# Summing two step outputs on GpSimd before the fold of layer 2, in a three-layer interaction tower

## Chip, cores and metric

One Trainium2 chip, one core. The metric is the device time of one execution in microseconds, median over several runs.

## Reference

32 embedding tables are looked up for 2048 samples (16 numbers per table), and the result `e` goes through three interaction layers and a small dense tower:

```python
x0 = xk = e                                   # (2048, 32, 16)
for W in (W0, W1, W2):                        # W: (32, 32 or 64, 64)
    xk = relu(einsum('bmd,bhd,mhk->bkd', x0, xk, W))
    outs.append(sum(xk, axis=2))              # (2048, 64) each
h = concat(outs + [dense_ctx], axis=1)        # (2048, 208)
h = relu(h @ W_top1 + b_top1)                 # 512
h = relu(h @ W_top2 + b_top2)                 # 256
y = h @ W_top3                                # (2048, 1)
```

The sum over the 16 embedding dimensions (axis 2) is what this document calls the fold. All is float32.

## The kernel before, in words

The batch is cut into 16 blocks of 128 samples. A block holds 16 x 128 = 2048 columns (dimension by sample) and is worked in two steps of 1024 columns, so there are 32 steps; block c has steps 2c and 2c+1. For every step each layer is one *group*: layer 0 has one *unit* of 5 tiles, layers 1 and 2 have two units (g = 0 and 1) of 8 tiles each. A tile is a product of a rotated copy of x0 (`rot`) with the replicated previous output (`x_rep`, copied by ScalarE into the PSUM buffer `x_ps`), 128 x 1024, and TensorE contracts it with two matmuls of 512 columns into the two 64-row halves of `acc`. VectorE makes most products, two tiles to an instruction, into a ring of three buffers `zv` (L408). GpSimd makes 13 of a block's tiles into a ring of four, `zp` (L344), and between them issues the table gathers (L331). SyncE issues all other loads in a fixed order; `load_x_rep` (L242) reads a group's output `x_sb` back as the next layer's replicated input.

The order of groups is written out in `group_order` (L40): for t = 0, 1, ...: layer 1 of step t+1, layer 0 of step t+2, layer 2 of step t. All engines walk through the units in that order, each in its own program order, and meet at counting semaphores.

Around the change:

- When a group's last matmul is done, ScalarE moves `acc` to `xs[layer][s % 2]` with a Relu (`evacuate`, L441, counter `evacuated`), two steps later overwriting it; it therefore waits until the fold of the block has read it.
- The dense tower works a block in five small stages that share one PSUM bank `top_ps`, in the order of `top_order` (L106): before the change fold2 of block c-1, fold01 of block c (layers 0 and 1), then h1, h2 and y of block c-1. Each stage is a handful of matmuls on TensorE, ended by an increment of `top_written`, and a ScalarE copy out of the bank (`fold01_out`, `fold2_out`, `h1_out`, ...), ended by an increment of `top_read`. Stage number `TURN[...]` starts only when `top_read` has reached that number, that is, when all earlier stages have been copied out.
- On TensorE the stages are put into the stream of the big matmuls just ahead of the last VectorE product of a unit (L617 to L640). `top_fold2` (L563) has 8 matmuls of 128 columns: two steps' outputs by four dimensions each, all into the same 64 rows.
- On ScalarE, iteration n of the loop over units first fills `x_ps` for unit n+1 (`fill`, L428, which for layers 1 and 2 waits for the `x_rep` load), then evacuates, then does the copies out.

```python
for n, (layer, s, g) in enumerate(UNITS):
    ...
        fill(n + 1)
    if g == 0 and n > 1:
        evacuate(*GROUPS[GROUP[layer, s] - 1])
    ...
    if (layer, g) == (2, 1) and s % 2 == 0:
        fold01_out(s // 2)
```

Of the kernel before, what the change touches and what calls it, by code (L numbers as in the profile page):

```python
# [5 lines left out]
BATCH, FIELDS, DIM, HID = 2048, 32, 16, 64  # L6
P = 128
BLOCK = P
BLOCKS = BATCH // BLOCK
BANK = 512  # L10
STEP = 2 * BANK
COLS = DIM * BLOCK
STEPS = BATCH * DIM // STEP
STEPS_PER_BLOCK = STEPS // BLOCKS
GROUP_D = BANK // BLOCK
# [35 lines left out]
GROUP = {key: n for n, key in enumerate(GROUPS)}  # L51
# [54 lines left out]
def top_order():  # L106

    order = []
    for c in range(BLOCKS + 1):
        if c > 0:  # L110
            order.append(("fold2", c - 1))
        if c < BLOCKS:
            order.append(("fold01", c))
        if c > 0:
            order += [("h1", c - 1), ("h2", c - 1), ("y", c - 1)]
    return order


TURN = {key: n for n, key in enumerate(top_order())}


def build(nc, dense_t, ids, tables, w0a, w0b, w1, w2, w_top1, b_top1, w_top2, b_top2, w_top3, out):
    F32, I32 = mybir.dt.float32, mybir.dt.int32
    ALU, ACT = mybir.AluOpType, mybir.ActivationFunctionType
# [7 lines left out]
    with ctx:  # L132
        def sb(name, shape, dt=F32):
            return ctx.enter_context(nc.sbuf_tensor(name, shape, dt))
# [4 lines left out]
        def sem(name):  # L139
            return ctx.enter_context(nc.semaphore(name))  # L140

        ident = sb("ident", [P, P])
        fold = sb("fold", [P, HID])
# [15 lines left out]
        x_rep = [sb("x1_rep", [P, HALVES, STEP]), sb("x2_rep", [P, HALVES, STEP])]  # L159

        xs = [[sb(f"x{n + 1}_sb{h}", [P, BANK]) for h in range(2)] for n in range(3)]
        zv = sb("zv", [P, RING, 2, STEP])
        zp = sb("zp", [P, POOL_RING, STEP])

# [8 lines left out]
        top_ps = pb("top_ps", [P, TOP1 // P, BLOCK])  # L173
# [12 lines left out]
        x_ps_ready = sem("x_ps_ready")  # L186
        zv_ready, zp_ready = sem("zv_ready"), sem("zp_ready")
        zv_used, zp_used = sem("zv_used"), sem("zp_used")
        evacuated = sem("evacuated")
        dense_in = [sem("dense_even_in"), sem("dense_odd_in")]  # L190
        top_written, top_read = sem("top_written"), sem("top_read")
        y_ready, out_written = sem("y_ready"), sem("out_written")
# [135 lines left out]
        @block.gpsimd  # L328
        def _(pool):
            def gather(b, f, done):  # L330
                nc.gpsimd.indirect_dma_start(emb[b % 2][:, f, :], None, tables[f],  # L331
                                             bass.IndirectOffsetOnAxis(ap=idx[b % 2][:, f:f + 1], axis=0)
                                             ).then_inc(done, 16)

            def product(layer, s, g, i):
                n = POOLED[layer, s, g] + i
                j = pool_tiles(layer, s, g)[i]
                if i == 0:
                    pool.wait_ge(x_rep_in[layer - 1][g], 32 * (s + 1))
                if READERS[s, j][1][0] == n:  # L340
                    pool.wait_ge(rot_in[s % SETS][j], 16 * (s // SETS + 1))
                if n >= POOL_RING:
                    pool.wait_ge(zp_used, n + 1 - POOL_RING)
                nc.gpsimd.tensor_tensor(out=zp[:, n % POOL_RING, :], in0=rot[s % SETS][:, j, :],  # L344
                                        in1=x_rep[layer - 1][:, g, :], op=ALU.mult).then_inc(zp_ready, 1)

            def next_gather(n):

                b, f = 2 + n // FIELDS, n % FIELDS
                if f == 0:  # L350
                    if b == 2:
                        pool.wait_ge(first_transposed, FIELD_GROUPS)
                    else:
                        pool.wait_ge(transposed, b - 2)
                    pool.wait_ge(idx_in[b % 2], 16 * loads(b))
                gather(b, f, gathered[b % 2])

            nc.gpsimd.memset(ident[:, :], 0.0).then_inc(ident_ready, 1)
            nc.gpsimd.memset(fold[:, :], 0.0).then_inc(fold_ready, 1)
            pool.wait_ge(ident_ready, 1)  # L360
            nc.gpsimd.affine_select(out=ident[:, :], in_=ident[:, :], compare_op=ALU.not_equal, fill=1.0, base=0,
                                    pattern=[[-1, P]], channel_multiplier=1).then_inc(ident_ready, 1)
            pool.wait_ge(idx_in[0], 16)
            for f in range(FIELDS):
                gather(0, f, first_gathered[f // FIELD_GROUP])
            for n, base in enumerate((0, -HID)):
                pool.wait_ge(fold_ready, n + 1)
                nc.gpsimd.affine_select(out=fold[:, :], in_=fold[:, :], compare_op=ALU.not_equal, fill=1.0, base=base,
                                        pattern=[[-1, HID]], channel_multiplier=1).then_inc(fold_ready, 1)
            pool.wait_ge(idx_in[1], 16)  # L370
            for f in range(FIELDS):
                gather(1, f, gathered[1])

            n = 0
            while n < EARLY:
                next_gather(n)
                n += 1
            for layer, s, g in UNITS[UNIT[1, 1, 0]:]:
                if layer == 0:
                    continue  # L380

                products = len(pool_tiles(layer, s, g))
                due = n
                for i in range(products):
                    product(layer, s, g, i)
                    due += PER_UNIT // products
                    while n < min(due, (BLOCKS - 2) * FIELDS):
                        next_gather(n)
                        n += 1
                if products == 0:  # L390
                    for _ in range(PER_UNIT):
                        next_gather(n)
                        n += 1

        @block.vector
        def _(dve):
# [24 lines left out]
        def _(act):  # L421
# [26 lines left out]
            def fold01_out(c):  # L448
                act.wait_ge(top_written, TURN["fold01", c] + 1)
                nc.scalar.activation(top_z[c % 2][:, 0, :], top_ps[:, 0, :], ACT.Copy).then_inc(top_read, 1)  # L450

            def fold2_out(c):
                act.wait_ge(top_written, TURN["fold2", c] + 1)
                nc.scalar.activation(top_z[c % 2][0:HID, 1, :], top_ps[0:HID, 2, :], ACT.Copy).then_inc(top_read, 1)
# [25 lines left out]
            for n, (layer, s, g) in enumerate(UNITS):  # L480

                if n == 1:
                    evacuate(0, 0)
                if n + 1 < len(UNITS):
# [3 lines that stand above are left out]
                if (layer, g) == (1, 0) and s >= 5 and s % 2 == 1:  # L488
                    y_out((s - 5) // 2)
                if (layer, s, g) == (1, 0, 1):  # L490
                    copy_x0t(1)
                if (layer, g) == (2, 0) and s % 2 == 1 and s + 3 < STEPS:
                    copy_x0t((s + 3) // 2)
                if layer == 0 and s % 2 == 0 and s >= 4:
                    fold2_out(s // 2 - 2)
                if layer == 0 and s % 2 == 1 and s >= 5:
                    h1_out((s - 5) // 2)
                if (layer, s, g) == (2, STEPS - 2, 0):
                    fold2_out(BLOCKS - 2)
                if (layer, g) == (2, 1) and s % 2 == 0:  # L500
                    fold01_out(s // 2)
                if (layer, g) == (2, 1) and s % 2 == 1 and s >= 3:
                    if s == STEPS - 1:
                        h1_out(BLOCKS - 2)
                    h2_out((s - 3) // 2)
# [8 lines left out]
        def _(pe):  # L514
# [46 lines left out]
                ins.then_inc(top_written, 1)  # L561

            def top_fold2(c):  # L563
                pe.wait_ge(evacuated, GROUP[2, 2 * c + 1] + 1)
                pe.wait_ge(top_read, TURN["fold2", c])
                for h in range(2):
                    for d in range(GROUP_D):
                        ins = nc.tensor.matmul(top_ps[0:HID, 2, :], fold[:, :],  # L568
                                               xs[2][h][:, d * BLOCK:(d + 1) * BLOCK],
                                               start=(h == 0 and d == 0), stop=(h == 1 and d == GROUP_D - 1))  # L570
                ins.then_inc(top_written, 1)

            def top_h1_mm(c):
# [32 lines left out]
            for layer, s, g in UNITS:  # L606
# [14 lines left out]
                if layer == 0 and s % 2 == 1 and 3 <= s < STEPS - 1:  # L621
                    transpose((s + 1) // 2)
                if (layer, g) == (1, 1):
                    if s % 2 == 1 and s >= 3:
                        top_fold2((s - 3) // 2)
                    elif s >= 4 and s % 2 == 0:
                        top_h1_mm((s - 4) // 2)
                if (layer, g) == (2, 0):
                    if s == STEPS - 2:
                        top_fold01(BLOCKS - 1)  # L630
                    elif s == STEPS - 1:
                        top_h1_mm(BLOCKS - 2)
                    elif s % 2 == 1 and s >= 3:
                        top_h2_mm((s - 3) // 2)
# [50 lines left out]
```

## Time and profile before

| | before |
|---|---|
| time, median of 3 runs | 1247.42 us (1247.13 to 1248.85) |
| profiled execution, own time | 1246.43 us |
| its span | 1244.6 us |
| TensorE matmul busy | 1173.0 us (94%), 6144 records |
| VectorE busy | 1100.1 us (88%) |
| GpSimd busy | 966.7 us (78%) |
| ScalarE busy | 265.1 us (21%) |
| mean granted TensorE clock | 0.999 of full speed |

The profiler shows each float32 matmul as two records. Matmuls are pipelined, and the end of a record is modelled, so that the next record starts before the one ahead has ended. The time between two starts is what a matmul costs; the length shown is not. PE is TensorE, PEld its weight loads, DVE VectorE, ACT ScalarE, POOL GpSimd, SPq the DMA issues of SyncE. A name after an arrow in brackets is what ended the idle time ahead of an instruction.

### The profile page before, as it was taken

The numbers are of one execution on the slowest core, as the hardware profiler recorded it, in microseconds if no ns is written. First come the engines' busy times: TensorE is split into PE (matmuls) and PEld (weight loads), VectorE is DVE, ScalarE is ACT, GpSimd is POOL, SyncE is SP. The second block draws the span as 40 slices with busy tenths as digits, with TensorE's granted clock in tenths as the row PEclk, the third lists the DMA queues.
The fourth block names the chain that finished last, engine by engine and source line by source line (L and its number), as shares of the span: only waits on it lengthen the run. The fifth ranks groups of instructions, "written<-read, shape, count | busy, mean of one in ns | idle before, by whom it ended". The sixth has DMA issues, their size and how long they took to land.

```text
span 1244.6 us, 15726 instructions
## 1 busy us (share of the span) xinstructions
PE 1173.0 (94%) x6144; PEld 595.0 (48%) x6144; DVE 1100.1 (88%) x534; ACT 265.1 (21%) x420; POOL 966.7 (78%) x721
## 2 busy tenths in 40 slices
PE   0189999999999999999999999999999999999998
PEld 0023346364554636455463645546364554636454
DVE  0199999998999999899999989999998999999993
ACT  0021222222222122222212222221222222122211
POOL 7777888888788887888888887887878888644430
PEclk9999999999999999999999999999999999999999
DMA  3587677765667776566677656677765666766410
GB/s 91 150 261 236 196 225 224 211 201 155 198 197 215 223 194 205 165 202 192 219 223 204 203 159 195 194 220 223 204 205 145 205 195 221 221 194 212 120 35 1
DMA packets 116554, 234.49 MB, mean 188 GB/s; under 512 B 20768, under 2 KB 46384, under 8 KB 116480
## 3 DMA queue, kind: packets, MB, share of 16 engines
q1 hardware_dynamic: 100064, 229.26, 56.8%
q0 software_dynamic: 16384, 4.23, 5.4%
q8 instruction: 48, 0.79, 0.3%
q14 instruction: 26, 0.21, 0.1%
q10 hardware_dynamic: 32, 0.01, 0.0%
HBM read 157.91 MB, written 8.40 MB: 134 GB/s over the span
## 4 chain that ended last, share of the span: by engine, by line
PE 87%; POOL 5%; DVE 3%; issue 2%; DMA 2%; SPq 1%; ACT 0%; ACTq 0%; POOLq 0%; DVEq 0%
PE acc L528 76%; DVE zv L408 3%; POOL emb_even L331 3%; PE top_ps L587 3%; POOL emb_odd L331 2%; PE top_ps L568 2%; PE top_ps L558 2%; PE top_ps L577 1%; PE top_ps L579 1%; DMA x_rep<-x_sb 1%; PE top_ps L594 1%; PE pt L523 1%; DMA emb_odd<-tbl,idx_odd 0%; SPq L238 0%; DMA x_rows<-x0t_odd 0%
## 5 line engine op out<-in xcount | busy, mean ns | idle before, releaser
L408 DVE TENSOR_TENSOR zv<-x_ps,rot 128x2048 f32<-128x2048 f32 (+1 forms) x533 | 1099.6, 2120 | 112.8 <-PE acc L528 61.3
L528 PE MATMUL acc<-zv,w_sb 128*64 128x512 f32 x3296 | 776.7, 594 | 3.6 <-DVE zv L408 3.4
L344 POOL TENSOR_TENSOR zp<-rot,x_rep 128x1024 f32<-128x1024 f32 x200 | 475.6, 2381 | 112.2 <-DMA x_rep<-x_sb 100.7
L528 PEld LDWEIGHTS acc<-zv,w_sb 128*64 128x64 f32 x3296 | 321.8, 137 | 362.2 <-issue 229.3
L331 POOL DMA_INDIRECT emb_even<-tbl,idx_even x256 | 244.8, 956 | 66.7 <-issue 63.7
L331 POOL DMA_INDIRECT emb_odd<-tbl,idx_odd x256 | 245.0, 957 | 65.0 <-issue 63.2
L439 ACT ACTIVATE x_ps<-x_rep 128x1024 f32<-128x1024 f32 x128 | 132.2, 1033 | 500.0 <-DVE zv L408 334.5
L528 PE MATMUL acc<-zp,w_sb 128*64 128x512 f32 x800 | 221.9, 592 | 2.0 <-POOL zp L344 2.0
L528 PE MATMUL acc<-zv,w 128*64 128x512 f32 x640 | 156.8, 607 | 16.9 <-DVE zv L408 16.9
L528 PEld LDWEIGHTS acc<-zp,w_sb 128*64 128x64 f32 x800 | 84.6, 137 | 89.5 <-issue 52.4
L445 ACT ACTIVATE x_sb<-acc 128x512 f32<-128x512 f32 x96 | 57.4, 597 | 294.8 <-PE acc L528 294.1
L528 PEld LDWEIGHTS acc<-zv,w 128*64 128x64 f32 x640 | 60.4, 139 | 83.0 <-issue 56.9
L439 ACT ACTIVATE x_ps<-quad 128x1024 f32<-128x1024 f32 x32 | 32.9, 1029 | 102.3 <-DVE zv L408 85.6
L604 PE MATMUL pt<-ident,emb_even 128*128 128x128 f32 x4 | 1.9, 469 | 42.5 <-DMA emb_even<-tbl,idx_even 42.5
L587 PEld LDWEIGHTS top_ps<-top_h,wt 128*128 128x128 f32 x256 | 29.8, 191 | 13.6 <-issue 12.2
L558 PEld LDWEIGHTS top_ps<-x_sb,fold 128*64 128x64 f32 x512 | 32.9, 136 | 5.8 <-issue 1.2
L587 PE MATMUL top_ps<-top_h,wt 128*128 128x128 f32 x256 | 32.8, 281 | 1.2 <-ACT top_h L459 1.2
L568 PEld LDWEIGHTS top_ps<-x_sb,fold 128*64 128x64 f32 x256 | 28.8, 137 | 10.5 <-issue 8.7
L558 PE MATMUL top_ps<-x_sb,fold 128*64 128x128 f32 x512 | 33.0, 273 | 0.3 <-issue 0.3
L568 PE MATMUL top_ps<-x_sb,fold 128*64 128x128 f32 x256 | 30.6, 273 | 1.6 <-ACT x_sb L445 1.6
L604 PEld LDWEIGHTS pt<-ident,emb_even 128*128 128x128 f32 x4 | 0.7, 183 | 43.3 <-DMA emb_even<-tbl,idx_even 29.1
L459 ACT ACTIVATE top_h<-top_ps,bt 128x128 f32<-128x128 f32 x64 | 18.2, 373 | 8.7 <-PE top_ps L579 8.7
(33 smaller groups left out, 155.2 us busy)
## 6 DMA issues: line engine op xcount, KB each, us to landing
rot<-x_rows SPq DMA_DIRECT2D x256, 512.0 KB, 9.2
x_rep<-x_sb SPq DMA_DIRECT2D x256, 256.0 KB, 4.9
quad<-x_rows SPq DMA_DIRECT2D x32, 512.0 KB, 5.3
emb_even<-tbl,idx_even POOLq DMA_INDIRECT x256, 2.3
emb_odd<-tbl,idx_odd POOLq DMA_INDIRECT x256
x_rows<-x0t_odd SPq DMA_DIRECT2D x16, 256.0 KB
x_rows<-x0t_even SPq DMA_DIRECT2D x14, 256.0 KB, 4.7
w_sb<-w SPq DMA_DIRECT2D x2, 512.0 KB, 5.0
```

Source lines behind the costliest of these rows:

```text
L331: nc.gpsimd.indirect_dma_start(emb[b % 2][:, f, :], None, tables[f], bass.IndirectOffsetOnAxis(ap=idx[b % 2][:, f:f + 1], axis=0)).then_in ...
L344: nc.gpsimd.tensor_tensor(out=zp[:, n % POOL_RING, :], in0=rot[s % SETS][:, j, :], in1=x_rep[layer - 1][:, g, :], op=ALU.mult).then_inc(zp ...
L408: nc.vector.tensor_tensor(out=zv[:, n % RING, 0:tiles, :], in0=bass.AP(x_ps[unit % 2], 0, [[STEP, P], [0, tiles], [1, STEP]]), in1=rot[s % ...
L439: nc.scalar.activation(x_ps[unit % 2][:, :], src, ACT.Copy).then_inc(x_ps_ready, 1)
L445: nc.scalar.activation(xs[layer][s % 2][:, :], acc[GROUP[layer, s] % 2][:, :], ACT.Relu).then_inc(evacuated, 1)
L459: ins = nc.scalar.activation(top_h1[:, t, :], top_ps[:, t, :], ACT.Relu, bias=bt1[:, t:t + 1])
L523: ins = nc.tensor.transpose(pt[:, g, :], by_group[:, g, :], ident[:, :])
L528: ins = nc.tensor.matmul(acc[bank][HID * ab:HID * ab + HID, :], weights, z[:, ab * BANK:(ab + 1) * BANK], start=first, stop=last)
L558: ins = nc.tensor.matmul(top_ps[HID * layer:HID * layer + HID, 0, :], fold[:, :], xs[layer][h][:, d * BLOCK:(d + 1) * BLOCK], start=(h == ...
L568: ins = nc.tensor.matmul(top_ps[0:HID, 2, :], fold[:, :], xs[2][h][:, d * BLOCK:(d + 1) * BLOCK], start=(h == 0 and d == 0), stop=(h == 1 ...
L577: nc.tensor.matmul(top_ps[:, t, :], wt1[:, 0, t * P:(t + 1) * P], top_z[c % 2][:, 0, :], start=True, stop=False)
L587: ins = nc.tensor.matmul(top_ps[:, u, :], wt2[:, t, u * P:(u + 1) * P], top_h1[:, t, :], start=(t == 0), stop=(t == TOP1 // P - 1))
```

## The change

GpSimd adds the layer-2 outputs of a block's two steps into a new buffer `x3_sum` (128 x 512), once per block, and `top_fold2` takes 4 matmuls of that sum where it took 8 of the two parts. The stage also moves: on TensorE from unit (layer 1, odd step, g = 1) to unit (layer 2, even step, g = 0), which comes two groups later; in `top_order` from ahead of fold01 of the next block to behind it; on ScalarE `fold2_out` from layer 0's even step to right behind `fold01_out`. In the diff, `sum_x3` and its calls are GpSimd's, the `fold2_out` calls ScalarE's, and `top_fold2` and its calls TensorE's.

```diff
     for c in range(BLOCKS + 1):
-        if c > 0:
-            order.append(("fold2", c - 1))
         if c < BLOCKS:
             order.append(("fold01", c))
         if c > 0:
+            order.append(("fold2", c - 1))
             order += [("h1", c - 1), ("h2", c - 1), ("y", c - 1)]
...
+            def sum_x3(c):
+
+                pool.wait_ge(evacuated, GROUP[2, 2 * c + 1] + 1)
+                if c > 0:
+                    pool.wait_ge(top_written, TURN["fold2", c - 1] + 1)
+                nc.gpsimd.tensor_tensor(out=x3_sum[:, :], in0=xs[2][0][:, :], in1=xs[2][1][:, :], op=ALU.add
+                                        ).then_inc(x3_summed, 1)
...
+                if (layer, g) == (1, 1) and s % 2 == 1 and s >= 3:
+                    sum_x3((s - 3) // 2)
+            sum_x3(BLOCKS - 1)
...
-                if layer == 0 and s % 2 == 0 and s >= 4:
-                    fold2_out(s // 2 - 2)
-                if (layer, s, g) == (2, STEPS - 2, 0):
-                    fold2_out(BLOCKS - 2)
                 if (layer, g) == (2, 1) and s % 2 == 0:
                     fold01_out(s // 2)
+                    if s >= 2:
+                        fold2_out(s // 2 - 1)
...
             def top_fold2(c):
-                pe.wait_ge(evacuated, GROUP[2, 2 * c + 1] + 1)
+                pe.wait_ge(x3_summed, c + 1)
                 pe.wait_ge(top_read, TURN["fold2", c])
-                for h in range(2):
-                    for d in range(GROUP_D):
-                        ins = nc.tensor.matmul(top_ps[0:HID, 2, :], fold[:, :],
-                                               xs[2][h][:, d * BLOCK:(d + 1) * BLOCK],
-                                               start=(h == 0 and d == 0), stop=(h == 1 and d == GROUP_D - 1))
+                for d in range(GROUP_D):
+                    ins = nc.tensor.matmul(top_ps[0:HID, 2, :], fold[:, :], x3_sum[:, d * BLOCK:(d + 1) * BLOCK],
+                                           start=d == 0, stop=d == GROUP_D - 1)
...
                 if (layer, g) == (1, 1):
-                    if s % 2 == 1 and s >= 3:
-                        top_fold2((s - 3) // 2)
-                    elif s >= 4 and s % 2 == 0:
+                    if s >= 4 and s % 2 == 0:
                         top_h1_mm((s - 4) // 2)
                 if (layer, g) == (2, 0):
                     if s == STEPS - 2:
                         top_fold01(BLOCKS - 1)
+                    if s % 2 == 0 and s >= 2:
+                        top_fold2(s // 2 - 1)
```

## Rows read from the trace of the kernel before

**Rows 1.** Windows of the steady part: busy us (x instructions) of each engine.
```profile
600.00:680.00 80.00, 80.00 (x422) 40.45 (x422) 75.33 (x38) 18.19 (x29) 67.83 (x51) 1.00 0.70 209
```

**Rows 2.** Waits in 600 to 1180 us: who waited for whom, total us, times, longest.
```profile
DVE zv L408 <- PE acc L528: 32.8, 56, 1.3
...
PEld acc L528 <- DVE zv L408: 2.5, 9, 0.3
```

**Rows 3.** TensorE in order of time: start, length, merged instructions.
```profile
685.49 1.89 PE L528 MATMUL acc<-zv,w_sb 128*64 128x512 f32 x8
687.21 1.80 PE L568 MATMUL top_ps<-x_sb,fold 128*64 128x128 f32 x15
...
689.65 3.76 PE L528 MATMUL acc<-zv,w 128*64 128x512 f32 x16
693.08 1.96 PE L558 MATMUL top_ps<-x_sb,fold 128*64 128x128 f32 x31
...
700.84 2.74 PE L528 MATMUL acc<-zv,w_sb 128*64 128x512 f32 x11
```

**Rows 4.** ScalarE in order of time, same stretch.
```profile
674.55 0.60 ACT L445 ACTIVATE x_sb<-acc 128x512 f32<-128x512 f32 x1 [3.06 <-PE acc L528]
...
696.07 0.60 ACT L445 ACTIVATE x_sb<-acc 128x512 f32<-128x512 f32 x1 [3.68 <-PE acc L528]
701.52 1.03 ACT L439 ACTIVATE x_ps<-x_rep 128x1024 f32<-128x1024 f32 x1 [4.86 <-DMA x_rep<-x_sb]
702.48 0.26 ACT L450 ACTIVATE top_z_even<-top_ps 128x128 f32<-128x128 f32 x1
706.39 1.03 ACT L439 ACTIVATE x_ps<-x_rep 128x1024 f32<-128x1024 f32 x1 [3.65 <-DVE zv L408]
```

**Rows 5.** TensorE and ScalarE at the same place of two other blocks.
```profile
264.72 2.74 PE L528 MATMUL acc<-zv,w_sb 128*64 128x512 f32 x11
266.12 0.26 ACT L450 ACTIVATE top_z_even<-top_ps 128x128 f32<-128x128 f32 x1
...
482.78 4.19 PE L528 MATMUL acc<-zv,w_sb 128*64 128x512 f32 x18
485.57 0.26 ACT L450 ACTIVATE top_z_odd<-top_ps 128x128 f32<-128x128 f32 x1
```

**Rows 6.** The load of x_rep: us from issue to landing, min/median/max.
```profile
DMA to landing us min/median/max: 4.3/4.9/5.9
```

**Rows 7.** VectorE in order of time around the fold of layer 2.
```profile
612.46 4.67 DVE L408 TENSOR_TENSOR zv<-x_ps,rot 128x2048 f32<-128x2048 f32 x2
617.41 1.22 DVE L408 TENSOR_TENSOR zv<-x_ps,rot 128x1024 f32<-128x1024 f32 x1 [0.28 <-PE acc L528]
```

**Rows 8.** GpSimd in order of time, from one block's sum slot on.
```profile
680.86 0.94 POOL L331 DMA_INDIRECT emb_even<-tbl,idx_even  x1 [0.30 <-issue]
681.83 2.39 POOL L344 TENSOR_TENSOR zp<-rot,x_rep 128x1024 f32<-128x1024 f32 x1
...
701.51 2.38 POOL L344 TENSOR_TENSOR zp<-rot,x_rep 128x1024 f32<-128x1024 f32 x1 [2.83 <-DMA x_rep<-x_sb]
```

**Rows 9.** The end: TensorE and ScalarE in order of time.
```profile
1203.07 1.96 PE L558 MATMUL top_ps<-x_sb,fold 128*64 128x128 f32 x31
1233.82 1.96 PE L568 MATMUL top_ps<-x_sb,fold 128*64 128x128 f32 x16 [1.58 <-ACT x_sb L445]
...
1205.34 0.26 ACT L450 ACTIVATE top_z_odd<-top_ps 128x128 f32<-128x128 f32 x1
1233.17 0.60 ACT L445 ACTIVATE x_sb<-acc 128x512 f32<-128x512 f32 x1 [0.62 <-ACT top_y L472]
```

**Rows 10.** Windows with TensorE idle; the column after GpSimd's is the granted clock.
```profile
66.00:69.00 3.00, 1.23 (x6) 0.49 (x8) 2.71 (x2) 0.00 (x0) 2.36 (x3) 0.98 1.00 331
69.00:72.30 3.30, 3.30 (x10) 0.72 (x8) 2.93 (x3) 1.03 (x1) 2.38 (x4) 0.50 0.92 270
1228.00:1244.60 16.60, 10.88 (x80) 8.00 (x76) 0.00 (x0) 3.79 (x12) 0.00 (x0) 1.00 0.00 1
```

More of the change, by code:

```diff
@@ L161, in build @@
         xs = [[sb(f"x{n + 1}_sb{h}", [P, BANK]) for h in range(2)] for n in range(3)]
+        x3_sum = sb("x3_sum", [P, BANK])
         zv = sb("zv", [P, RING, 2, STEP])
@@ L188, in build @@
         zv_used, zp_used = sem("zv_used"), sem("zp_used")
-        evacuated = sem("evacuated")
+        evacuated, x3_summed = sem("evacuated"), sem("x3_summed")
         dense_in = [sem("dense_even_in"), sem("dense_odd_in")]
```

## The prediction, on record before the changed kernel was run

> **What bounds the kernel now.** I read the busy shares first, then windows of the steady part, then the waits, then each engine in order of time. In the steady part TensorE is busy for all of 80.00 us while VectorE is busy for 75.33 [rows 1], and in 580 us VectorE waits 56 times, 32.8 us in all, for TensorE to free a buffer, while TensorE's weight loads wait for VectorE 2.5 us in all [rows 2]. So TensorE's own queue sets the pace and VectorE is close behind, with some 4 us of slack in each block. The reader is to see a strict period: TensorE's product of the same place stands at 264.72 us in block 2 and at 482.78 in block 5 [rows 5], 218.06 later, and at 700.84 in block 8 [rows 3], again 218.06 later: 72.69 us per block. Whatever is taken from TensorE's stream or put into it, also as a wait, shows once per block, as long as VectorE stays ahead.
>
> **What the matmuls give.** Eight records of a tile pair take 687.21 - 685.49 = 1.72 us, so a tile takes 0.86 us. From the first record of fold2 (687.21) to the first of the next group (689.65) lie 2.44 us, with one tile in it [rows 3]: fold2 costs 1.58 us per block. Its 8 matmuls into one half of the array should take half of what fold01's pairs do per instruction; fold01, 8 pairs, runs from 693.08 and the stream goes on 1.7 us later, so a 128-column matmul is 0.21 us and 8 are 1.71, of which 0.13 is hidden by the neighbours. Four cost 4 x 0.21 = 0.86, or 0.73 if as much is hidden; I take 0.73. The matmuls give 0.85 us per block, 12 to 13 us over the run, if nothing else happens.
>
> **The new wait.** The stage order is now fold01 of block c, then fold2 of block c-1. Both sit close together on TensorE: fold01 in layer 0's even step, fold2 at the end of the very next unit, (layer 2, even step, g = 0), ahead of its last VectorE product. fold2 may start only when `top_read` shows that fold01 has been copied out. That copy is `fold01_out` (L450), and on ScalarE it stands behind `fill(n + 1)`, here the fill for layer 1 of the next even step, which waits for its `x_rep` load. That load is issued when layer 0's group is evacuated. In block 8 the evacuation ends at 696.67, the load lands 4.86 us later, the fill runs at 701.52 and the copy from 702.48 to 702.74 [rows 4]. TensorE reaches the place of the new fold2 at 700.84 [rows 3]. Before the change nothing there needed the copy; h1, its next user, comes 20 us later. Now TensorE stands: 702.74 - 700.84 = 1.90 us, and 0.05 more from ScalarE's end to TensorE's start (1233.77 to 1233.82 at the end of the run [rows 9]).
>
> All of this hangs on TensorE's end of layer 0's group, so the wait doesn't shrink when everything ahead is 1.58 us earlier: evacuation, load, fill and copy follow that group, and so does TensorE's own arrival. The load can't get faster from it: its time from issue to landing is 4.3 to 5.9 us, median 4.9 [rows 6]. Measured in the same way the wait is 1.66 us in block 2, the shortest, and 3.05 in block 5, the longest [rows 5]; the mean of all 14 pairs of blocks 1 to 14 is 2.08. With the 0.05 I take 2.13 us, between 1.7 and 3.1.
>
> Behind the waiting matmul stand 8 records of the unit's last product and everything after. VectorE fills its ring of three and then waits too, so the time can't be made up later: it starts its product after that only when the buffer is free, as it does now.
>
> **VectorE where fold2 leaves.** At (layer 1, odd step) TensorE gave VectorE 1.58 us to catch up. In the block before, VectorE's first two products for layer 0's group run back to back from 612.46 to 617.13 [rows 7]; TensorE begins that group one period before 689.65 [rows 3], at 616.96, and the second product 1.72 later, at 618.68. Without fold2 it would be there at 617.10, and must wait until 617.18: 0.08 us. Then VectorE's own waits for TensorE there (0.28 us ahead of the next product [rows 7], more ahead of the one after) fall away and it is ahead again. Bounds: 0 and, had it no lead left, 0.8 us. I take 0.08.
>
> **GpSimd's add.** 128 x 512 elements, half of a product's 128 x 1024 at 2.38 us [rows 8]: 1.2 us, between 1.2 and, if all were fixed cost, 2.4. In a steady block it comes after the gather that ends at 681.80 [rows 8]; the evacuation that it waits for was over at 675.15 [rows 4], so it doesn't wait. The sum is there at about 683, and fold2 wants it at 699 or later. The two products behind it move by 1.2 us; TensorE takes the second of them, made by 689.0, one tile (0.86) ahead of 700.84 [rows 3], at 699.98, so 11 us cover it. The next product then waits 2.83 us for `x_rep` [rows 8], which swallows the shift. No DMA is added; the gathers queued behind move by 1.2 us. Cost: nothing. Without this cover it would be 1.2 us per block.
>
> The Trainium skill (GPSIMD Engine Reference, Engine selection) says to keep a two-input elementwise operation on VectorE, since GpSimd is about half as fast. The trace agrees: GpSimd takes 2.38 us for 1024 columns, where VectorE takes two tiles from 612.46 to 617.13, about 2.2 us for 2048. By that rule the add costs twice what it would on VectorE, but as long as it is hidden the sum stays the same.
>
> **ScalarE.** `fold2_out` now waits behind `fold01_out` for the four matmuls: about 0.05 + 0.86 + 0.2, then its own 0.26, so ScalarE is free at 704.1. Its next work, a fill, waits for VectorE until 706.39 [rows 4]. Hidden, with 2.2 us to spare; one `top_read` later h1 finds what it needs.
>
> **The sum.** Per steady block -1.58 + 0.73 + 2.13 + 0.08 = +1.36 us, and 14 such blocks give +19.0. For the last pair (block 15's fold01, block 14's fold2) the two stages stand directly behind each other: fold01 starts at 1203.07 and ends 1.72 later, at 1204.79, and the copy ends at 1205.60 [rows 9], so TensorE waits 0.86 us and saves 0.85: nothing. At the very end the evacuation of layer 2 (ends 1233.77) is followed by the add (1.2, and 0.1 for one more handover) and 4 matmuls in the place of 8 (-0.86): +0.4. In all +19.5 us. The profiled execution took 1246.43 us (its span 1244.6 and 1.8 around it), so 1265.9; the median of the runs stands 1.0 above that execution, so 1266.9. I say 1266.5, 1.5% slower.
>
> **Rivals.**
> 1. *Faster: the wait doesn't bind.* If `x_rep` landed some 2 us sooner, the copy would be out when TensorE arrives and the 0.85 us of 15 blocks remain, less 0.4 at the end: 1247.4 - 12.4 = 1235. For it: the DMA queues have less to do just then and other fills wait for VectorE instead. Against it: the load never lands in under 4.3 us [rows 6], and it would need 2.8. The point of decision is a wait of 0.85 us, at which the change is worth nothing. The shortest seen is 1.66 [rows 5].
> 2. *The clock falls.* TensorE now idles about 2 us in every block. At the start of this trace, after idle stretches, the granted clock stood at 0.50 (1.2 of 2.4 GHz) from 69.0 to 72.3 us; at the end it stayed at 1.00 though TensorE was idle for 5.7 of 16.6 us, in pieces [rows 10]. If each wait brought those 3.3 us at half clock, that is 1.65 us more per block, 14 x 1.65 = 23: 1290. The idle pieces at the end, 1.58 us the longest [rows 9], are about as long as the new ones, and did nothing. The Trainium skill (TensorE: Matmul & The Clock Gate, Loop structure matters more than you think) warns that a wait between bursts of matmuls sends the clock down; the first window bears that out, the last one doesn't for short pieces.
> 3. *GpSimd is late.* TensorE would wait for the sum or for `zp` in place of the copy. It takes an add that ends 16 us later than worked out, or a lost cover of 11 us; each us beyond costs 14 us. At the dearest add (2.4 us, as bound) nothing is late but the end: 1268.
>
> **How the numbers follow.** The forecast (the wait is there, at its size) has 0.87; rival 1 0.06; a wait shrunk to about 0.85, so no change, 0.02; rival 2 0.04; rival 3 0.01. The forecast's own range takes the wait at 1.7 everywhere (14 x 0.92 = 12.9, and 0.4: 1260.7) and, at the upper end, at 2.6 with 0.2 from VectorE (14 x 1.95 = 27.3: 1275). Waits of 3.1 in all blocks would be 1281; only one of 14 was that long. I widen the lower end a little for matmuls hidden better: 1258 to 1276. That leaves out 0.13 of the cases. About 0.2% is what a measurement can tell from no change: faster 0.06, same 0.03, slower 0.91.
>
> **What would show it.** In the changed profile: a wait of TensorE (or its weight loads) at the fold2 line for ScalarE's copy `top_z<-top_ps` of L450's successor, 15 times, some 30 us in all; a period of about 74.05 us per block; 128 records of fold2 instead of 256; VectorE's waits for TensorE longer by some 20 us; GpSimd with 16 adds of about 1.2 us, and no wait of TensorE for them but the last; clock 1.00 throughout. I'm wrong if the period is under 72.69, if no wait stands there, or if its mean is far from 2.1 us.

## The result and the profile after

| | before | changed |
|---|---|---|
| median | 1248.13 us (1247.13 to 1249.56, 4 runs) | 1277.22 us (1275.07 to 1280.25, 4 runs) |
| profiled execution, own time | 1246.43 us | 1275.07 us |
| its span | 1244.6 us | 1273.2 us |
| mean granted TensorE clock | 0.999 | 0.993 |

The ratio is 1.0234, 95% interval 1.0209 to 1.0258: slower, as forecast, but by 29 us where 19.5 were forecast, and just outside the range.

The place of the new fold2 in block 8, TensorE in order of time (start, length, what, idle time before it), answers to [rows 3]. In the rows of the changed kernel L576 is `top_fold2`, L461 `fold01_out`, L465 `fold2_out`, L450 the fill, L456 `evacuate` and L363 the add; `x3_sum` stands there as `x_sum`, since names lose their numbers.

```profile
710.97 1.89 PE L537 MATMUL acc<-zv,w_sb 128*64 128x512 f32 x8
712.68 1.03 PE L537 MATMUL acc<-zp,w_sb 128*64 128x512 f32 x4
715.50 0.95 PE L576 MATMUL top_ps<-x_sum,fold 128*64 128x128 f32 x7 [1.79 <-ACT top_z_even L461]
716.18 0.64 PE L537 MATMUL acc<-zv,w_sb 128*64 128x512 f32 x1
```

and ScalarE beside it, which answers to [rows 4]:

```profile
708.61 0.60 ACT L456 ACTIVATE x_sb<-acc 128x512 f32<-128x512 f32 x1 [2.45 <-PE acc L537]
714.13 1.03 ACT L450 ACTIVATE x_ps<-x_rep 128x1024 f32<-128x1024 f32 x1 [4.92 <-DMA x_rep<-x_sb]
715.09 0.26 ACT L461 ACTIVATE top_z_even<-top_ps 128x128 f32<-128x128 f32 x1
716.59 0.27 ACT L465 ACTIVATE top_z_odd<-top_ps 64x128 f32<-64x128 f32 x1 [1.24 <-PE top_ps L576]
```

The chain that was read off the old trace is there link by link: evacuation until 709.21, 4.92 us for the load, the fill, the copy of fold01 until 715.35, and only then TensorE's fold2. Its last tile started at 712.68 and takes 0.86, so TensorE was free at 713.54 and stood until 715.50, for 1.96 us. Over the run it waits 15 times for this copy (waits: who for whom, total us, times, longest):

```profile
DVE zv L419 <- PE acc L537: 89.0, 90, 4.6
PE top_ps L576 <- ACT top_z_odd L461: 15.2, 8, 2.6
PE top_ps L576 <- ACT top_z_even L461: 12.9, 7, 1.9
PE top_ps L576 <- POOL x_sum L363: 2.9, 1, 2.9
```

That is 28.1 us by the view, which counts a wait from the modelled end of the record ahead, 0.17 us after TensorE could have gone on (1.79 in the row above, 1.96 by starts). Counted by starts, as the forecast counted, it is some 30 us, as forecast. The period is 74.08 us on average without the two half-clock stretches below, where 74.05 was forecast; VectorE's waits for TensorE grew from 61.3 to 89.0 us, where some 20 more were forecast. The last row is the add at the end of the run. What the forecast did not have is in windows (busy us of each engine, then the granted clock, as in [rows 10]): two stretches in mid-run, each beginning at the end of a wait or 1.2 us behind it, and a third at the end, at half clock.

```profile
600.00:680.00 80.00, 78.17 (x412) 36.79 (x410) 74.05 (x36) 18.18 (x29) 67.14 (x49) 1.00 0.70 196
491.87:495.28 3.41, 3.19 (x13) 2.57 (x15) 0.03 (x1) 0.35 (x2) 2.96 (x3) 0.50 0.96 273
939.00:942.40 3.40, 3.40 (x10) 1.83 (x8) 0.23 (x1) 0.24 (x1) 3.08 (x3) 0.51 0.92 311
1259.87:1266.70 6.83, 5.57 (x24) 5.06 (x24) 0.00 (x0) 0.27 (x1) 0.76 (x1) 0.50 0.00 0
```

TensorE, busy for all 80.00 us before [rows 1], is now busy for 78.17.

### The profile page after: what moved, and what is told of

Its sections match the earlier page's. It is cut to its first block, busy times and chain, and to the rows that moved or that the text cites. A ratio compares the mean times of both kernels' runs of the same rounds, so it can differ in the third digit from the quotient of the medians.

```text
span 1273.2 us, 15501 instructions
## 1 busy us (share of the span) xinstructions
PE 1169.6 (92%) x6016; PEld 537.3 (42%) x6016; DVE 1097.4 (86%) x534; ACT 266.5 (21%) x420; POOL 986.4 (77%) x737
## 4 chain that ended last, share of the span: by engine, by line
PE 75%; DMA 8%; POOL 6%; issue 5%; DVE 3%; ACT 2%; SPq 2%; POOLq 0%; ACTq 0%; DVEq 0%
PE acc L537 65%; DMA x_rep<-x_sb 7%; DVE zv L419 3%; POOL emb_even L331 3%; POOL emb_odd L331 2%; PE top_ps L594 2%; PE top_ps L567 2%; PE top_ps L584 1%; PE top_ps L576 1%; ACT x_ps L450 1%; PE top_ps L586 1%; SPq L251 1%; SPq L238 1%; ACT x_sb L456 1%; PE pt L532 1%
## 5 line engine op out<-in xcount | busy, mean ns | idle before, releaser
L537 PEld LDWEIGHTS acc<-zv,w_sb 128*64 128x64 f32 x3296 | 303.8, 137 | 382.6 <-issue 275.1
L450 ACT ACTIVATE x_ps<-x_rep 128x1024 f32<-128x1024 f32 x128 | 132.1, 1032 | 553.2 <-DVE zv L419 361.7
L537 PE MATMUL acc<-zp,w_sb 128*64 128x512 f32 x800 | 217.3, 592 | 2.4 <-POOL zp L344 2.4
L537 PEld LDWEIGHTS acc<-zp,w_sb 128*64 128x64 f32 x800 | 76.8, 137 | 97.7 <-issue 65.8
L456 ACT ACTIVATE x_sb<-acc 128x512 f32<-128x512 f32 x96 | 57.4, 598 | 249.8 <-PE acc L537 249.2
L537 PEld LDWEIGHTS acc<-zv,w 128*64 128x64 f32 x640 | 43.1, 139 | 102.7 <-issue 80.3
L450 ACT ACTIVATE x_ps<-quad 128x1024 f32<-128x1024 f32 x32 | 32.9, 1028 | 101.2 <-DVE zv L419 82.7
L576 PE MATMUL top_ps<-x_sum,fold 128*64 128x128 f32 x128 | 18.7, 294 | 31.0 <-ACT top_z_odd L461 15.2
L363 POOL TENSOR_TENSOR x_sum<-x_sb 128x512 f32<-128x512 f32 x16 | 20.6, 1286 | 31.6 <-ACT x_sb L456 31.4
L576 PEld LDWEIGHTS top_ps<-x_sum,fold 128*64 128x64 f32 x128 | 15.0, 147 | 43.4 <-issue 40.2
L567 PEld LDWEIGHTS top_ps<-x_sb,fold 128*64 128x64 f32 x512 | 29.0, 137 | 9.8 <-issue 9.8
L567 PE MATMUL top_ps<-x_sb,fold 128*64 128x128 f32 x512 | 30.7, 273 | 0.4 <-issue 0.4
```

Of the source, the lines that this page charges most:

```text
L363: nc.gpsimd.tensor_tensor(out=x3_sum[:, :], in0=xs[2][0][:, :], in1=xs[2][1][:, :], op=ALU.add).then_inc(x3_summed, 1)
L450: nc.scalar.activation(x_ps[unit % 2][:, :], src, ACT.Copy).then_inc(x_ps_ready, 1)
L456: nc.scalar.activation(xs[layer][s % 2][:, :], acc[GROUP[layer, s] % 2][:, :], ACT.Relu).then_inc(evacuated, 1)
L537: ins = nc.tensor.matmul(acc[bank][HID * ab:HID * ab + HID, :], weights, z[:, ab * BANK:(ab + 1) * BANK], start=first, stop=last)
L567: ins = nc.tensor.matmul(top_ps[HID * layer:HID * layer + HID, 0, :], fold[:, :], xs[layer][h][:, d * BLOCK:(d + 1) * BLOCK], start=(h == ...
L576: ins = nc.tensor.matmul(top_ps[0:HID, 2, :], fold[:, :], x3_sum[:, d * BLOCK:(d + 1) * BLOCK], start=d == 0, stop=d == GROUP_D - 1)
```

## Experiments

The theory: TensorE pays for waiting on fold01's copy, which stands behind a fill on ScalarE; GpSimd's add is free but for the last. The rival: the add itself disturbs the others. Then, on what the forecast missed: does the clock fall because of the waits, and what does the end cost?

**1. The copy first.** On ScalarE, in the changed kernel:

```diff
+                if (layer, g) == (2, 1) and s % 2 == 0:
+                    fold01_out(s // 2)
                 if n + 1 < len(UNITS):
                     fill(n + 1)
...
-                if (layer, g) == (2, 1) and s % 2 == 0:
-                    fold01_out(s // 2)
-                    if s >= 2:
-                        fold2_out(s // 2 - 1)
+                if (layer, g) == (2, 1) and s % 2 == 0 and s >= 2:
+                    fold2_out(s // 2 - 1)
```

> The changed kernel, and on ScalarE the copy of fold01 goes ahead of the fill that waits for x_rep; nothing else moves. Theory (TensorE pays for waiting on that copy): the wait of about 2.1 us per block is gone, the period falls from 74.0 to 72.69 - 1.58 + 0.73 + 0.13 = 71.97 us, no half-clock stretch in mid-run, and the run takes 1237 to 1240 us, 0.992 to 0.994 of the kernel before. Rival (GpSimd's add disturbs the others: its time, or its traffic in SBUF): the period stays above 73 us and the run above 1255 us, since the add is still there.

Measured: 1242.65 us (1241.27 to 1244.57), ratio 0.9955 (0.9938 to 0.9971). 35 us less than the changed kernel, from the order of two instructions on an engine that is 21% busy. ScalarE, then TensorE, in order of time:

```profile
691.80 0.60 ACT L456 ACTIVATE x_sb<-acc 128x512 f32<-128x512 f32 x1 [2.45 <-PE acc L537]
692.30 0.27 ACT L461 ACTIVATE top_z_even<-top_ps 128x128 f32<-128x128 f32 x1
697.58 1.03 ACT L450 ACTIVATE x_ps<-x_rep 128x1024 f32<-128x1024 f32 x1 [5.01 <-DMA x_rep<-x_sb]
...
695.88 1.03 PE L537 MATMUL acc<-zp,w_sb 128*64 128x512 f32 x4
696.74 0.93 PE L576 MATMUL top_ps<-x_sum,fold 128*64 128x128 f32 x7
697.61 5.31 PE L537 MATMUL acc<-zv,w_sb 128*64 128x512 f32 x23
...
769.56 5.31 PE L537 MATMUL acc<-zv,w_sb 128*64 128x512 f32 x23
```

The copy is out at 692.57, fold2 follows the last tile after 0.86 us with no idle time, and the period is 769.56 - 697.61 = 71.95 us, as forecast to 0.02, and no stretch in mid-run is at half clock. The rival is refuted: the add is still there. But the run is 2.7 us above the forecast's upper edge. The last 15 us of the profiled execution ran at half clock:

```profile
1226.80:1241.80 15.00, 10.52 (x44) 8.88 (x44) 0.00 (x0) 2.30 (x8) 0.28 (x1) 0.50 0.00 0
```

**2. The sum alone.** The kernel before with `sum_x3` and the 4 matmuls; TensorE's and ScalarE's places and `top_order` are the old ones.

```diff
+            def sum_x3(c):
...
-                pe.wait_ge(evacuated, GROUP[2, 2 * c + 1] + 1)
+                pe.wait_ge(x3_summed, c + 1)
                 pe.wait_ge(top_read, TURN["fold2", c])
...
+                for d in range(GROUP_D):
+                    ins = nc.tensor.matmul(top_ps[0:HID, 2, :], fold[:, :], x3_sum[:, d * BLOCK:(d + 1) * BLOCK],
```

> One part of the change alone: the kernel before with GpSimd's add and 4 matmuls of the sum, fold2 at its old place and in its old turn. Theory: all of the loss was in the move, so the period falls by 8 halved matmuls, 0.85 us, to 71.84 us; less 12.8 us over 15 blocks, plus 0.5 us at the end for the add (3 if the clock falls there): 1234 to 1238 us, 0.990 to 0.993. Rival (the add disturbs): 1247 us or more.

Measured: 1238.86 us (1236.58 to 1240.84), ratio 0.9923 (0.9906 to 0.9941). TensorE at the same place of two neighbouring blocks:

```profile
690.39 2.04 PE L540 MATMUL acc<-zv,w_sb 128*64 128x512 f32 x8
...
762.20 2.04 PE L540 MATMUL acc<-zv,w_sb 128*64 128x512 f32 x8
```

The period is 71.81 us, where 71.84 was expected. So one part of the change is a gain, 9.0 us; the other part (experiment 3) loses four times as much. The time is 0.9 us above the upper edge, again with a half-clock stretch at the end.

**3. The move alone.** The changed order and places on all engines, but 8 matmuls of the two parts and no `sum_x3`.

> The other part alone: the changed order and places, but fold2 takes its 8 matmuls of the two parts, and there is no add. Theory: the wait is there in full, and the matmuls saved are not: period 72.69 + 2.1 + 0.13 = 74.9 us, 31 us more over 14 blocks, some 2 to 5 us for half-clock stretches and the first block: 1280 to 1287 us, ratio 1.026 to 1.031. Rival (the add is what costs): about 1247 to 1255 us.

Measured: 1284.25 us (1282.65 to 1285.82), ratio 1.0286 (1.0269 to 1.0303). The waits:

```profile
PE top_ps L566 <- ACT top_z_even L450: 14.9, 7, 3.0
PE top_ps L566 <- ACT top_z_odd L450: 14.9, 8, 2.8
```

The same 30 us of waiting with no add in the kernel, and the time is inside the forecast, 36.4 us above the kernel before. That settles the theory against the rival from the other side. Two of the 14 waits of blocks 1 to 14 had a half-clock stretch behind them.

**4. The add alone, unused.** The kernel before with `sum_x3` for blocks 0 to 14; the tower still takes the two parts, so the result of the add is read by nobody.

```diff
                     act.wait_ge(top_written, TURN["fold2" if layer == 2 else "fold01", s // 2 - 1] + 1)
+                    if layer == 2:
+                        act.wait_ge(x3_summed, s // 2)
```

> The kernel before, with GpSimd's add of each block put into its queue where the change has it (not for the last block), and its result read by nobody; ScalarE's overwriting of the parts waits for it. The dense tower is unchanged. Theory: the add is hidden behind GpSimd's lead of 11 us: 1247 to 1249 us, ratio 0.999 to 1.001, period 72.69. Rival (the add disturbs VectorE or delays the loads): 1250 us or more, VectorE's products longer than 2.28 us.

Measured: 1248.2 us (1246.23 to 1250.19, 10 runs), ratio 0.9998 (0.9988 to 1.0008). The add in GpSimd's queue, and TensorE one period apart:

```profile
684.26 1.29 POOL L364 TENSOR_TENSOR x_sum<-x_sb 128x512 f32<-128x512 f32 x1
...
698.29 2.04 PE L541 MATMUL acc<-zv,w_sb 128*64 128x512 f32 x8
...
770.98 2.04 PE L541 MATMUL acc<-zv,w_sb 128*64 128x512 f32 x8
```

72.69 us, as before to the last digit, and the median product of VectorE took 2.28 us in both. The hidden add costs nothing.

**5 and 6. Longer waits.** The changed kernel with one, then two, ScalarE copies of 64 x 1024 elements (read by nobody) ahead of fold01's copy, to see whether waits bring the clock down:

```diff
                 if (layer, g) == (2, 1) and s % 2 == 0:
+                    if s >= 2:
+                        for r in range(2):
+                            nc.scalar.activation(pad[HID * r:HID * r + HID, :], wt2[HID * r:HID * r + HID, :, :], ACT.Copy)
                     fold01_out(s // 2)
```

> The changed kernel with one more ScalarE copy of 64 x 1024 elements (about 1.0 us, its result read by nobody) right ahead of the copy of fold01, so that TensorE's wait is about 3.1 us instead of 2.1. Theory (the wait is paid in full, and the longer a wait, the surer the clock falls after it): 15 x 1.0 = 15 us more from the waits alone, and half-clock stretches after most waits instead of after two, up to 13 x 1.7 = 22 us: 1300 to 1315 us. Rival (the two half-clock stretches of the changed kernel came by chance and not from the wait's length): 1277 + 15 = 1292 us, with two or three such stretches.

> The same with two such copies: a wait of about 4.1 us. Theory: 30 us from the waits and at least one half-clock stretch after every wait, 13 x 1.7 = 22 us or more: 1325 to 1345 us. Rival (chance): 1307 us.

Measured: 1290.7 us (1288.2 to 1300.46), ratio 1.0366 (1.0322 to 1.041), with one copy; 1332.72 us (1330.34 to 1337.81), ratio 1.0686 (1.0656 to 1.0716), with two. Waits and windows of the kernel with two copies:

```profile
PE top_ps L580 <- ACT top_z_odd L462: 32.3, 8, 5.0
PE top_ps L580 <- ACT top_z_even L462: 28.3, 7, 4.3
...
352.70:359.50 6.80, 5.09 (x17) 3.59 (x19) 0.00 (x0) 1.81 (x4) 5.86 (x6) 0.50 0.97 335
277.60:281.00 3.40, 3.40 (x11) 1.82 (x9) 0.48 (x1) 0.09 (x1) 3.24 (x2) 0.50 0.97 334
```

With two copies the waits come to 60.6 us, 32 more than in the changed kernel; the run is 55.5 us longer. In the trace 13 of the 14 waits of blocks 1 to 14 have a half-clock stretch at their end or behind them. TensorE is busy for 53.5 us in these 13, against 6.6 in the changed kernel's two. Half of the difference, 23.4 us, is an estimate of what the clock cost, and it makes up the rest (23): the forecast of 1325 to 1345 holds, and chance (1307) is out. With one copy the forecast of 1300 to 1315 failed: the waits came to 40.4 us, 12 more than in the changed kernel and not 15, only 2 of the 14, of 2.6 to 3.5 us, had such a stretch behind them in the profiled execution, and the median is close to the rival's 1292. One of its runs, though, took 1300.46 us at a mean clock of 0.984, against 0.991 in the profiled one. So waits of this size brought the clock down sometimes, and those of 4.0 to 5.1 us nearly always. Within 1.7 to 3.5 us no growth with length is shown: 2 of 14 at a mean wait of 2.1 us in the changed kernel, 2 of 14 at 3.0 us here.

**7. The sum alone, with a direct end.** Experiment 2, but the last block's fold takes its 8 matmuls of the two parts and has no add:

```diff
+                if c == BLOCKS - 1:
+                    pe.wait_ge(evacuated, GROUP[2, 2 * c + 1] + 1)
+                else:
+                    pe.wait_ge(x3_summed, c + 1)
...
+                parts = [xs[2][0], xs[2][1]] if c == BLOCKS - 1 else [x3_sum]
```

> GpSimd's sum and 4 matmuls at the old place and in the old turn for blocks 0 to 14; the last block's fold takes its 8 matmuls directly, without an add. Theory (at the end the add is on the path, and the idle time before it brings the clock down): the end of the run is that of the kernel before, 3 to 5 us less than with the add: 1234 to 1236 us, ratio 0.988 to 0.991, clock 1.00 at the end. Rival (the half-clock stretch at the end comes anyway): 1238 us.

Measured: 1234.5 us (1234.03 to 1235.07), ratio 0.9891 (0.9875 to 0.9908), the fastest of all. The end of experiment 2 and then of this kernel, TensorE in order of time:

```profile
1223.73 1.56 PE L579 MATMUL top_ps<-x_sum,fold 128*64 128x128 f32 x8 [2.92 <-POOL x_sum L364]
1225.75 0.76 PE L587 MATMUL top_ps<-top_z_odd,wt 128*128 128x128 f32 x2 [0.45 <-ACT top_z_odd L466]
1230.73 3.78 PE L597 MATMUL top_ps<-top_h,wt 128*128 128x128 f32 x16 [1.23 <-ACT top_h L471]
```

```profile
1221.41 1.96 PE L583 MATMUL top_ps<-x_sb,fold 128*64 128x128 f32 x16 [1.58 <-ACT x_sb L456]
1223.82 0.46 PE L592 MATMUL top_ps<-top_z_odd,wt 128*128 128x128 f32 x2 [0.45 <-ACT top_z_odd L465]
1227.08 2.05 PE L602 MATMUL top_ps<-top_h,wt 128*128 128x128 f32 x16 [1.23 <-ACT top_h L470]
```

With the add TensorE idles 2.92 us before the fold in place of 1.58, and the 16 records of h2 then take 3.78 us in place of 2.05. The windows of the same two ends show the clock, 0.50 and 1.00:

```profile
1224.20:1234.40 10.20, 8.52 (x38) 7.67 (x36) 0.00 (x0) 1.41 (x5) 0.00 (x0) 0.50 0.00 0
1219.00:1231.60 12.60, 7.46 (x58) 5.94 (x56) 0.00 (x0) 3.17 (x10) 0.00 (x0) 1.00 0.00 1
```

Over the profiled executions the split is clean. In all five kernels with the add ahead of the last fold (the changed one, experiments 1, 2, 5 and 6; idle 2.6 to 2.9 us there) the clock falls to half around that fold. In the six without it (the kernel before, experiments 3, 4, 7, 8 and 9; idle 1.6 us) it stays at 1.00 until TensorE's last matmul.

**8. The changed kernel with a direct end.** The same edit on the changed kernel.

> The changed kernel, with the last block's fold taken directly from the two parts in 8 matmuls, without an add. Theory: the end costs what it did before, 3 us less than in the changed kernel: 1273 to 1275 us, the waits for fold01's copy as before. Rival (the end is not what went wrong): 1277 us.

Measured: 1272.94 us (1270.34 to 1274.37), ratio 1.0195 (1.0175 to 1.0215): 4.3 us less, and just below the forecast's lower edge of 1273. The waits for fold01's copy come to 28.1 us, as before the edit. Three of the 14 of blocks 1 to 14 have a half-clock stretch at their end or behind them in the profiled execution.

**9. Both repairs.** Experiment 1 with the direct end.

> Both repairs on the changed kernel: fold01's copy ahead of the fill, and the last block's fold in 8 matmuls without an add. Theory (the wait and the end, with the clock behind each, are the whole loss): the end gives back 4 to 5 us against the kernel with the copy first alone (1242.65): 1237 to 1239 us, ratio 0.991 to 0.993, period 71.95, clock 1.00 from block 1 to the end. Rival (the kernel with the copy first missed its forecast for another reason, in the place where fold2 now stands): 1241 us or more.

Measured: 1239.76 us (1237.78 to 1241.79), beside 1249.37 for the kernel before on that chip: ratio 0.9929 (0.9912 to 0.9945), period 71.95 us, and no half-clock stretch between the first block and the last microsecond. By the ratio it is inside the forecast, in microseconds 0.8 above it. With the copy and the end repaired the changed kernel is 0.7% faster than the one before; what it still lacks against experiment 7 are 0.14 us per block and something under 3 us that these runs split only in part. One piece is the wait for the copy of block 15's fold01, which stands directly ahead of block 14's fold2 on TensorE:

```profile
1195.39 0.95 PE L580 MATMUL top_ps<-x_sum,fold 128*64 128x128 f32 x7 [0.47 <-ACT top_z_odd L460]
```

## Why the prediction was partly wrong

The direction, the wait and its size came out as forecast. What failed is the sum's silence on the clock: rival 2's half-clock stretches were given no term, and "clock 1.00 throughout" was expected. In the profiled run the clock cost 3.3 us in mid-run and 2.6 at the end, 5.9 of the 9.1 us that the forecast of +19.5 missed; block 1 makes up 2.2 more. Step by step:

- **What bounds the kernel** held: a wait put into TensorE's stream showed in full, and a matmul taken from it too.
- **The matmuls** held in size. One sentence had it the wrong way round: the 8 matmuls into one half of the array don't take half of what fold01's pairs do per instruction. One of them costs as much as a whole pair, 0.21 us, and the sum rightly used that. From the trace, unit (layer 1, odd step, g = 1) shrank from 8.45 to 6.87 us, the 1.58 of the prediction, and the four matmuls cost 0.73 at the new place.
- **The new wait** held in mechanism and size: 1.96 to 2.73 us in blocks 1 to 14, mean 2.12, where 2.13 was taken. That it agrees to 0.01 is partly luck: the copy came 0.1 us sooner after TensorE's arrival than in the old trace, and the handover from ScalarE to TensorE took 0.15 us (715.35 to 715.50) and not 0.05. Experiments 1 and 3 show its cause. The argument that it doesn't shrink when what is ahead gets shorter held as well: 2.73 in block 5, the longest here as there. The general bound on the load did not: over all `x_rep` loads of the changed kernel issue to landing is 3.5 to 15.5 us, median 6.6; only at this place it stayed at about 5. In experiment 9, a faster kernel, the median is 10.7.
- **VectorE where fold2 leaves**: 0.13 us in place of 0.08.
- **GpSimd's add** held while hidden (experiment 4): 1.29 us, a little over the 1.2. VectorE's 4.67 us were for two instructions of 2048 columns, so 2.3 us each and not 2.2; GpSimd is half as fast per column all the same.
- **ScalarE** held: no fill came late for the copy of fold2.
- **The clock, rival 2, was priced as all or nothing**, and dismissed because idle pieces at the end "did nothing". That was one row of short pieces, and the new waits of 2.0 to 2.7 us are longer than its 1.58. They brought the clock down now and then: twice in the profiled run, behind its two longest waits, 1.6 and 1.7 us of loss, 3.3 together; the three other runs, with clocks of 0.990 to 0.992, lost more, which is where their extra 1.5 to 5.2 us point. The sum should have had a term for it.
- **The end** is the term of the sum that was furthest off for its size: +0.4 us was taken, 3.1 measured. The add came as worked out (+1.34), but TensorE's idle time of 2.92 us before the fold took the clock to 0.50 from 1259.87 to 1266.70. The four matmuls then took as long as eight had, so that nothing of the 0.86 came back, and the h1 stage took 1.7 us longer: 2.6 us for the clock. Experiments 7 and 8 give 4.4 and 4.3 us back with it, medians against medians. In experiment 2's profiled execution the end cost 4.4; in the changed kernel's it cost 3.1, and the rest of experiment 8's 4.3 is inside the 4 to 5 us by which the runs of these two kernels differ among themselves.
- **Block 1 was counted as a steady block.** It cost 3.6 us where 1.4 was taken. Here VectorE has no lead. In experiments 1, 3, 5, 6, 8 and 9 the first fold2 taken away gave TensorE only 0.67 to 0.75 of its 1.58 us. In the kernel before, the first row below, VectorE works through without a wait at this place; in the profiled run of the changed kernel it waited twice for its `rot` loads:

```profile
169.53 26.89 DVE L408 TENSOR_TENSOR zv<-x_ps,rot 128x2048 f32<-128x2048 f32 x13
...
178.17 2.29 DVE L419 TENSOR_TENSOR zv<-x_ps,rot 128x2048 f32<-128x2048 f32 x1 [0.53 <-DMA rot<-x_rows]
181.19 14.41 DVE L419 TENSOR_TENSOR zv<-x_ps,rot 128x2048 f32<-128x2048 f32 x7 [0.73 <-DMA rot<-x_rows]
```

The account for the profiled run: 14 blocks by 2.12 - 0.85 + 0.13 are 19.6 us, block 1 another 2.2, the clock in mid-run 3.3, start and block 15 another 0.4, the end 3.1: 28.6 us, and 1275.07 - 1246.43 = 28.64. The forecast had 19.5 of it. Why the `rot` loads came late there, and whether they do in each execution, stays open; experiments 3, 8 and 9 have no such wait at that place.

The Trainium skill (TensorE: Matmul & The Clock Gate, Loop structure matters more than you think) shows a long wait for a DMA ahead of every matmul as what makes TensorE go cold. Experiment 6 agrees with it for its waits of 4.0 to 5.1 us, 13 stretches behind 14 waits. Shorter waits in a stream that is otherwise full did it here too, less often: 9 of the 56 of blocks 1 to 14 in the changed kernel and experiments 3, 5 and 8, which were 1.7 to 3.5 us long.

Open: what decides, among waits of 2 to 3.5 us, which brings the clock down. In experiment 3 the waits of 3.16 and 2.96 us had no such stretch behind them, while those of 2.11 and 2.65 did.

## What to carry to other kernels

Before a stage is moved or its turn changed, look up who releases its resource, and what stands ahead of that instruction in its own engine's queue: here a copy of 0.26 us on a nearly idle engine stood behind a wait for a load, and cost 2.1 us of the busiest engine in each block. A stall on the engine that sets the pace may cost more than its length, since the clock can fall behind it; give it a term in the sum, as what happens sometimes, and not a rival that is all or nothing. Treat the last pass apart: an operation that is hidden in every block lies bare at the end.

## What the runs showed of the hardware

GpSimd's float32 add of two SBUF operands took 1.29 us for 128 x 512, its product 2.38 us for 128 x 1024; both are hidden beside VectorE's products (one PSUM and one SBUF operand), whose median stayed at 2.28 us. TensorE's clock fell to half behind 9 of 56 waits of 1.7 to 3.5 us in a stream of matmuls that was otherwise full (the 9 were 2.1 to 3.1 us long), and behind 13 of 14 waits of 4.0 to 5.1 us. In the small stages at the end it fell in the five kernels with an idle piece of 2.6 to 2.9 us, and in none of the six whose longest was 1.6 us. A 128-column float32 matmul into 64 rows cost 0.21 us, and so did a pair of them into both halves. Between issue and landing the `x_rep` load took 4.9 us (median) in the kernel before, 6.6 in the changed one and 10.7 in experiment 9, so an old trace's figure bounds it poorly.
